# Row 0's queries in block form: from a VectorE multiply to two ScalarE activations behind the copy of the queries

### What is the reference?

```python
energy = jnp.einsum('bhsk,bhtk->bhst', Q, K)
S = energy.shape[-1]
lengths = jnp.sum(energy[:, :, 0, :] != 0, axis=-1)
cols = jnp.arange(S)
energy = jnp.where(cols[None, None, None, :] >= lengths[:, :, None, None], -jnp.inf, energy)
if causal:
    energy = jnp.where(cols[None, :] > cols[:, None], -jnp.inf, energy)
score = jax.nn.softmax(energy / jnp.sqrt(jnp.asarray(dk, energy.dtype)), axis=-1)
out = jnp.einsum('bhst,bhtk->bhsk', score, V) * m
```

### What was edited?

VectorE's task `q0` goes out of the table and of VectorE's functions, with its semaphore. ScalarE now writes `q0` in `take_q_or_k`, after the two copies of the queries and the two drains that report them: for each half k, 16 columns of the head selector times the query as a scale per partition. It waits for the previous unit's bias (behind which the previous `e0` is over), and in the first unit for the constants and for the clearing of `q0`.

```diff
-    4: [("q_b", 0, (1,)), ("q0", 0, (1,)), ("ffn_scaled", 4, (1,))],
-    5: [("last_values", 3, ANY), ("key_on", 0, (2,)), ("q0", 0, (0,)), ("take_o1", 3, ANY), ("k_a", 0, (1,))],
+    4: [("q_b", 0, (1,)), ("ffn_scaled", 4, (1,))],
+    5: [("last_values", 3, ANY), ("key_on", 0, (2,)), ("take_o1", 3, ANY), ("k_a", 0, (1,))],
...
                     if layer_of(u) < 2:
-                        a = act.mul(f, src[:].rearrange("p (m s) -> p m s", m=KT), scale)
-                        if name == "q":
-                            a.then_inc(q_ready, 1)
+                        act.mul(f, src[:].rearrange("p (m s) -> p m s", m=KT), scale)
                         a = act.mul(hi, src[:].rearrange("p (m s) -> p m s", m=KT), scale)
...
                     a.then_inc(free, 1)
                     act.drain().then_inc(hi_ready, 1)
                     act.drain().then_inc(hi_out, 1)
+                    if name == "q" and layer_of(u) < 2:
+                        if nth_counted(u) > 1:
+                            act.wait_ge(bias_ready, nth_counted(u) - 1)
+                        else:
+                            act.wait_ge(const_in, 16 * CONSTS)
+                            act.wait_ge(q0_cleared, 1)
+                        for k in range(KT):
+                            a = act.activation(q0[:, k, 0:HEADS], headsel[:, k, :], ACT.Identity,
+                                               scale=f[:, k, 0:1])
+                        a.then_inc(q0_ready, 1)
...
-                def q0_columns(u):
-
-                    dve.wait_ge(q_ready, nth_counted(u))
-                    dve.tensor_tensor(q0[:, :, 0:HEADS], headsel[:], qk[u % 2][:, 0, :, 0:1].broadcast_to([P, KT, HEADS]),
-                                      ALU.mult).then_inc(q0_ready, 1)
...
-            dve.memset(q0[:], 0.0)
+            dve.memset(q0[:], 0.0).then_inc(q0_cleared, 1)
```

More of the change, by code:

```diff
@@ L272, in build @@
         q0_ready = sem("q0_ready")
+        q0_cleared = sem("q0_cleared")
         keep_ready = sem("keep_ready")
@@ L292, in build @@
         pj_full_dve = sem("pj_full_dve")
-        q_ready = sem("q_ready")
         mb_full = sem("mb_full")
@@ L1040, in row_mask @@
                     a.then_inc(maskdiag_ready, 1)
-                return {"mask0": mask_0, "q0": q0_columns, "count": count, "keep_T": keep_T, "key_on": key_on_and_bias,
+                return {"mask0": mask_0, "count": count, "keep_T": keep_T, "key_on": key_on_and_bias,
                         "take_v": take_v, "maxima": maxima, "divide": divide, "residual": residual, "norm": norm,
```

### Where does the old version spend its time?

The page is one execution under the profiler, slowest core; times in us unless marked ns, Lnnn a source line. Parts: engine busy times, 40 slices in busy tenths (PEclk is TensorE's granted clock), DMA queues, the critical chain, the costliest instruction groups (busy, mean ns, idle before and its releaser), DMA issues.

```text
span 1132.8 us, 26218 instructions
## 1 busy us (share of the span) xinstructions
PE 1031.3 (91%) x10112; PEld 757.3 (67%) x10112; DVE 836.6 (74%) x1891; ACT 696.2 (61%) x1400; POOL 439.9 (39%) x379
## 2 busy tenths in 40 slices
PE   4699999999999999999999999999899999998984
PEld 3478766656778767666677876666677876666642
DVE  7477777777777877776877777777777788777662
ACT  3256666666656676666665666656666667666563
POOL 6123443344233534444333344333423344444322
PEclk8699999999999999999999999999999999999999
DMA  6763332234444323233346233223444442323200
GB/s 138 183 94 59 61 55 39 39 47 85 87 76 95 67 40 57 39 51 60 75 94 102 58 63 53 38 40 48 85 86 77 91 72 40 58 39 56 40 21 19
DMA packets 82362, 74.43 MB, mean 66 GB/s; under 512 B 11664, under 2 KB 82112, under 8 KB 82112
## 3 DMA queue, kind: packets, MB, share of 16 engines
q1 hardware_dynamic: 82240, 72.77, 35.7%
HBM read 17.54 MB, written 4.20 MB: 19 GB/s over the span
## 4 chain that ended last, share of the span: by engine, by line
PE 58%; DVE 23%; DVEq 6%; DMA 4%; issue 4%; ACT 3%; POOL 1%; SPq 1%; ACTq 1%; POOLq 0%
PE pj L548 14%; PE po L711 11%; DVE rowmax L960 9%; PE pj L556 7%; PE mb L663 6%; DVEq L891 5%; PE eb L695 5%; PE pj L721 4%; DMA stack<-len_bias 3%; DVE xn L1026 2%; DVE y L988 2%; PE eb L689 2%; PE mb L659 2%; DVE stats L996 2%; PE pj L583 2%
## 5 line engine op out<-in xcount | busy, mean ns | idle before, releaser
L824 ACT ACTIVATE probs<-eb 128x512 f32<-128x512 f32 (+1 forms) x768 | 417.7, 563 | 306.6 <-PE eb L695 166.2
L960 DVE TENSOR_REDUCE rowmax<-mb 128x2 f16<-128x512 f32 x512 | 340.7, 693 | 99.2 <-PE mb L663 87.3
L663 PE MATMUL mb<-stack 65*128 65x256 f16 x1024 | 198.6, 275 | 19.1 <-DVE rowmax L960 14.6
L695 PE MATMUL eb<-stack 66*128 66x256 f16 x1024 | 196.7, 274 | 4.4 <-ACT probs L824 1.4
L447 POOL TENSOR_TENSOR hl<-qk,hl 128x512 f16<-128x512 f32 x96 | 113.6, 1183 | 221.2 <-ACTq L808 221.0
L711 PE MATMUL po<-probs,vt 128*32 128x256 f32 x3072 | 193.7, 370 | 1.0 <-ACT probs L824 1.0
L957 DVE TENSOR_REDUCE blockmax<-mb 128x3 f16<-128x384 f32 x256 | 137.8, 556 | 48.8 <-PE mb L660 41.5
L465 POOL TENSOR_TENSOR rstd<-var_eps,minus_half 128x2 f32<-128x2 f32 x64 | 44.8, 700 | 283.3 <-DVE var_eps L1001 283.3
L663 PEld LDWEIGHTS mb<-stack 65*128 65x128 f16 x1024 | 87.9, 98 | 80.6 <-DVE rowmax L960 49.1
L711 PEld LDWEIGHTS po<-probs,vt 128*32 128x32 f32 x3072 | 80.5, 109 | 68.5 <-issue 27.9
L695 PEld LDWEIGHTS eb<-stack 66*128 66x128 f16 x1024 | 94.9, 98 | 26.8 <-ACT probs L824 12.5
(11 more groups left out here) (111 smaller groups left out, 1854.3 us busy)
## 6 DMA issues: line engine op xcount, KB each, us to landing
stack<-hl SPq DMA_DIRECT2D x384, 128.0 KB, 4.1
stage<-in_xT SPq DMA_DIRECT2D x16, 256.0 KB, 3.5
x<-in_x SPq DMA_DIRECT2D x16, 256.0 KB, 2.8
stage<-in_ctxT SPq DMA_DIRECT2D x16, 256.0 KB, 3.2
out_y<-xn SPq DMA_DIRECT2D x16, 256.0 KB, 2.2
rows_sb<-in_rows SPq DMA_DIRECT2D x1, 1408.0 KB, 8.9
w_sb<-in_weights SPq DMA_DIRECT2D x1, 1280.0 KB, 12.1
stack<-negmax SPq DMA_DIRECT2D x48, 8.0 KB, 1.8
```

Of the source, the lines that this page charges most:

```text
L663: mm = pe.matmul(dst[:, t * SEQ:(t + 1) * SEQ], st[rws, 0, h, t * P:(t + 1) * P], st[rws, 1, h, :], start=True, stop=True)
L695: mm = pe.matmul(dst[:, t * SEQ:(t + 1) * SEQ], st[:, 1, h, t * P:(t + 1) * P], st[:, 0, h, :], start=True, stop=True)
L824: act.activation(probs[g % 2][:, h % HG, 0:cols_used], eb[n % 2][:, 0:cols_used], ACT.Exp, scale=SCALE).then_inc(probs_ready, 1)
L960: dve.tensor_reduce(most[:, :, h], src[:].rearrange("p (t k) -> p t k", t=ST), AX_X, ALU.max).then_inc(mb_free, 1)
```

### How long did it take before?

| | |
|---|---|
| median of 3 runs | 1134.97 us |
| lowest, highest | 1130.41 us, 2002.21 us |
| the profiled execution | 1135.15 us, span 1132.8 us |
| PE (TensorE matmul) busy | 1031.3 us, 91% |
| DVE (VectorE) busy | 836.6 us, 74% |
| ACT (ScalarE) busy | 696.2 us, 61% |
| POOL (GpSimd) busy | 439.9 us, 39% |
| granted TensorE clock, mean | 0.978 of full |

### Faster or slower?

The kernel now needs 1.2% more time.

The changed kernel took 1148.27 us (median of 6 runs; lowest 1144.68), the kernel before 1135.05 us beside it: a ratio of 1.0115 with a 95% interval of 1.0084 to 1.0145, some 13 us slower. One run of either lies far above the others (1452.74 and 2002.21 us; in the first the granted clock was 0.651) and is left out of the ratio. The profiled execution took 1149.61 us, with a span of 1147.8 us, 15.0 us more than the profiled one of before.

What follows compares the result with a forecast made beforehand. TensorE was taken to bound the kernel, busy for 91% of the span. ScalarE's lateness, 8 us, and nothing or 1 us for VectorE's relief made about +7 us: 1142 us, range 1130 to 1154 us.

Steps and rivals of the forecast that it cites:

- TensorE bounds the kernel here and VectorE's relief becomes idle time: Steps 4 to 6: TensorE, busy 91% of the span, is waited for; VectorE's saved 18.4 us work and 16.6 us waiting become idle.
- The cost of a pair, about 0.5 us: ScalarE, after the query copy: two activations of 16 columns, 200 to 300 ns each, about 0.5 us per unit, 16 us in 32.
- an activation of 256 columns takes its 566 ns mostly by length: ScalarE: 256 columns with scale and bias per partition take 566 ns, mostly by length; hence 200 to 300 ns for 16 columns.
- 0.25 us net for each of 32 units, 8 us: TensorE's wait for ScalarE's `oT` copy: stall grows 0.2 to 0.5 us where little slack, some given back; 8 us net.
- a late TensorE would then find later inputs ready: After TensorE's longer wait for `oT`: some of the 0.2 to 0.5 us is given back, leaving 0.25 us net per unit.
- Nothing or 1 us for VectorE's relief: VectorE, rid of its multiply and wait for the query copy: the time saved is credited with nothing or 1 us.
- The way to the other side: VectorE's delayed maxima hold TensorE back later: a quarter of its 35 us returns, ScalarE's lateness is absorbed, time near 1127 us.

### Why was the prediction right in its direction and low in its size?

**The main cause.** The two small activations stand ahead of ScalarE's copy of the attention product (`oT`), for which TensorE's transposes already wait, so ScalarE's lateness goes straight into TensorE, the engine that bounds the kernel. With the pair added alone, and VectorE's multiply left in, the kernel took 1144.21 us beside 1136.54 us, and timed again 1144.43 beside 1136.46 us: 7.7 to 8.0 us of a loss of 13 us (10.5 us when the changed kernel was timed again). With the pair moved behind that copy, all else as in the change, it took 1135.66 us: the loss was gone. With the pair doubled in place it took 1159.94 us.

Slot by slot this is regular. TensorE's wait for `oT` in four slots in a row that project units of layer 1 (slots 4 to 7), read from the timelines, and the time from the transposes of slot 3 to those of slot 7:

| kernel | wait in slots 4, 5, 6, 7 (us) | slot 3 to slot 7 (us) |
|---|---|---|
| before | 0, 0, 0.29, 0 | 156.67 - 74.83 = 81.84 |
| changed | 0.20, 0.34, 0.68, 0.46 | 160.34 - 76.95 = 83.39 |
| the pair added alone | 0.20, 0.33, 0.68, 0.46 | 160.89 - 77.66 = 83.23 |
| the pair doubled | 0.59, 0.72, 1.06, 0.86 | 163.22 - 78.63 = 84.59 |
| the pair behind the copy of `oT` | 0, 0, 0.29, 0 | 158.54 - 76.89 = 81.65 |
| neither engine makes q0 | 0, 0, 0.29, 0 | 160.03 - 78.38 = 81.65 |

Against before, one pair ahead of the copy costs 1.4 to 1.6 us in four slots, 0.35 to 0.39 us each, and two pairs cost 2.75 us, 0.69 us each. The kernels that have none there need 81.65 us, whether ScalarE makes q0 later or nobody does.

In slots that project layer 0 two exponentials stand between the pair and the copy, and a part of the lateness reaches TensorE earlier, where its next score product waits for one of them (in one such slot for 0.18 us, with the wait for `oT` up from 0.64 to 0.85 us). So both kinds of wait have to be added for the whole span. The next table has them, and beside them two sums of slot times, a slot counted from the transposes of one slot to those of the next. The first goes over the 32 slots of layers 0 and 1, undisturbed: each of the eight kinds of slot (four of either layer) by the shortest that the profile has of it, times four. The second goes over the 16 slots of layer 2, in which no kernel makes q0, as they were. Where there are two numbers, they are from two profiles.

| kernel | waits for `oT` and exponentials (us) | layers 0 and 1, undisturbed (us) | layer 2 (us) |
|---|---|---|---|
| before | 22.9 | 670.7 | 401.6 |
| changed | 33.8, 33.2 | 679.5, 679.3 | 404.8, 404.1 |
| the pair added alone | 33.5, 33.3 | 679.4, 679.6 | 397.1, 397.1 |
| the pair doubled | 45.2 | 691.8 | 400.6 |
| the pair behind the copy of `oT` | 22.9 | 668.8 | 402.0 |
| neither engine makes q0 | 22.9 | 668.8 | 398.7 |

One pair ahead of the copy adds 10 to 11 us of waiting and two add 22 us, with VectorE's multiply or without it. In the undisturbed slots the changed kernel and the pair alone are equal, 8.6 to 8.9 us above before. They differ in the slots of layer 2 alone, by 7 to 8 us.

**That TensorE bounds the kernel here and VectorE's relief becomes idle time: right.** With neither engine making q0, VectorE rid of its multiply and its wait, the kernel took 1138.99 us, not less than the 1136.54 us beside it. In one slot of a layer-1 unit VectorE was idle for 1.71 us about the place of the multiply before, and for 1.81 us in the changed kernel.

**The cost of a pair, about 0.5 us: right, its reason only in part.** It was 0.51 us, as two activations of 300 ns, the top of the 200 to 300 ns that were forecast, overlap; as the next exponential overlaps with its end too, what stands behind it is 0.4 us later. That an activation of 256 columns takes its 566 ns mostly by length was misread: with 16 columns one still takes 300 ns, over half of that.

**0.25 us net for each of 32 units, 8 us: about right.** With the pair alone the kernel was 7.7 to 8.0 us slower, and in undisturbed slots either kernel lost 8.6 to 8.9 us, 0.27 us a slot. Against the kernels that have no pair there and no multiply it is 10.5 to 10.8 us, 0.33 us a slot. Little of the 0.4 us is absorbed, and only by slack that was there: in slot 4 the wait grew by 0.20 us, from no wait at all. The idea that a late TensorE would then find later inputs ready was not borne out in the layer-1 slots, where the time from slot to slot grew by nearly as much as ScalarE was late.

**Nothing or 1 us for VectorE's relief: "nothing" held where the multiply was taken away, and a term for the clock was missing.** In the slots of layers 0 and 1 the changed kernel and the pair alone, which keeps the multiply, are equal. Without a pair in the way the relief may have been worth up to 2 us in these slots (668.8 us against 670.7 us), but neither kernel that has it so was faster as a whole. Yet the changed kernel was slower than the pair alone by 3.6 us (means of 11 and 14 runs), and the kernel in which nobody makes q0 slower by 2.4 us than the kernel before. In the profiles, the changed kernel and the pair alone differ in the slots of layer 2, where neither engine has to do with q0. These few microseconds, beside the 8 of the late copy, are most of what separates the 7 us that were forecast from the 10.5 to 13.2 us that were measured. Some 2.5 of the 3.6 us go with TensorE's granted clock, 0.9737 on average against 0.9771, by the 0.74 us for each 0.001 that 20 runs of the kernel before show. The stretches of low clock (0.50) follow gaps of TensorE. The Trainium skill, "TensorE: Matmul & The Clock Gate", section "What's actually happening", says that how busy the array has lately been sets its clock, with 1.2 GHz as the lower of two levels. The traces agree as far as they show it: TensorE was busy for 0.84 us of 2 us ahead of one stretch at 0.50 and for 1.08 us ahead of another. Why the changed kernel has more of these stretches, 9 and 7 in its two profiles against 2 and 3 with the pair alone (start and end of the span left out), is not shown. VectorE's absence alone does not make them: with the pair behind the copy of `oT` VectorE was relieved as well, and the clock was 0.9761 and the time that of before.

**The way to the other side**, that a quarter of VectorE's 35 us comes back and ScalarE's lateness is absorbed, did not occur: at most 2 us came back, and the lateness was not absorbed in any kernel that had the pair ahead of the copy.

So the time, 1148.27 us, lay within 1130 to 1154 us and on the side that was forecast, at nearly twice the forecast distance from before (13.2 us, not 7).

### What carries over to other kernels?

Ask of work that is moved to a less busy engine not how much idle time that engine has, but what stands next in its queue and who waits for that: 0.4 us ahead of a copy that the bounding engine waits for cost 8 us in 32 units, the same work behind that copy cost nothing that could be measured (a ratio of 0.9997, 0.9973 to 1.0021). When the bounding engine already waits at that place in some units, count most of the delay in all of them, and give back only slack that the rows show at that place. An engine that waits for the bounding engine right after the work that is taken from it gains nothing by the relief.

### What did the runs show of the hardware?

TensorE's mean granted clock differed from one execution to the next of the very same kernel, from 0.968 to 0.982 in 20 runs, and took the time along, from 1143.21 us to 1132.90 us (the lowest time, 1130.6 us, came at 0.981). That is 10 us, nearly the size of the effect that was looked for. Two profiles of one kernel differ too: the kernel with the pair added alone had a span of 1140.8 us at 0.976 in one profile and of 1137.8 us at 0.982 in the other. TensorE's waits for the copy of `oT` were steadier than the times: within a slot they came out alike to 0.01 us in both profiles of the pair alone and of the changed kernel, but for a few.
